# All attentions of a small vision tower: q, k and V of all tokens projected in one sweep and kept in SBUF, the next tile's scores issued ahead of this tile's turns

## The diff under test

q and k of all 1188 columns are projected first, in three chunks of 396 columns, into alternating PSUM banks, then V of all tiles; VectorE and ScalarE copy them to SBUF tiles that hold all tokens. The loop over the tiles then has only scores, turns and the products with V. The scores of tile t+1 are issued before the turns of tile t; p, the maxima and the sums have two buffers. Without `select` (L1, L2, at3) VectorE subtracts the row maximum from all scores in one instruction and ScalarE makes all 1296 exponentials of a row in one; the row sums come from a column of ones beside V (head width 17). ScalarE, no longer VectorE, copies the turned output. GpSimd's copy of the input tile is gone.

```diff
+            def even(pair):
+                return 2 * (pair % 4)
+            def odd(pair):
+                return 2 * (pair % 4) + 1
...
-                kt = sb(st, name + "_kt", [128, NQ, TW])
+                q_all = sb(st, name + "_q", [128, NQ, TP])
+                k_all = sb(st, name + "_k", [128, NQ, TP])
+                v_all = sb(st, name + "_v", [TW, NT, H, VW])
                 if rope:
-                    rot = sb(st, name + "_rot", [128, 4, NQ, TW])
-                vt = sb(st, name + "_vt", [TW, INNER])
-                p = sb(st, name + "_p", [TW, 4, 3, TW])
+                    rot = sb(st, name + "_rot", [128, 2, 2, BC])
+                p = sb(st, name + "_p", [TW, 2, 4, 3, TW])
                 pt = sb(st, name + "_pt", [TW, 4, 3, TW])
-                nmax = sb(st, name + "_nmax", [TW, 4, 3])
-                total = sb(st, name + "_total", [TW, H])
+                nmax = sb(st, name + "_nmax", [TW, 2, 4, 3])
+                total = sb(st, name + "_total", [TW, 2, H])
                 rtot = sb(st, name + "_rtot", [TW, H])
...
+                        def product(bank, w, i, cols):
+                            for k in range(KC):
+                                last = pe.matmul(ps[:, bank, :BC], w[:, k, i * 128:(i + 1) * 128], x[:, k, cols],
+                                                 start=k == 0, stop=k == KC - 1)
+                            return last
+                        def queries_and_keys(pair):
+                            c, rest = divmod(pair, QK_PAIRS // 3)
+                            i, cols = rest % NQ, slice(c * BC, (c + 1) * BC)
                             if rope:
+                                left, right = ((wq, rope[0]), (wk, rope[1]))[rest // NQ]
+                            else:
+                                left, right = wq, wk
+                            if pair >= 4:
+                                pe.wait_ge(even_filled.sem, even_filled.at(pair - 3))
+                            product(even(pair), left, i, cols).then_inc(even_made.sem, 1)
+                            if pair >= 4:
+                                pe.wait_ge(odd_filled.sem, odd_filled.at(pair - 3))
+                            product(odd(pair), right, i, cols).then_inc(odd_made.sem, 1)
...
+                        def value_side(bank, j, side):
+                            dst, t, columns = v_tile(j, side)
+                            width = columns.stop - columns.start
+                            for k in range(KC):
+                                last = pe.matmul(ps[:TW, bank, :width], x[:, k, t * TW:(t + 1) * TW], wv[:, k, columns],
+                                                 start=k == 0, stop=k == KC - 1 and not rope)
+                            if rope:
+                                last = pe.matmul(ps[:TW, bank, :width], ones_row[:, :TW], rope[4], start=False, stop=True)
+                            return last
...
+                            cols = slice(t * TW, (t + 1) * TW)
+                            if t:
+                                pe.wait_ge(scores_read.sem, scores_read.at(t))
                             if select is not None:
                                 for i in range(NQ):
+                                    pe.matmul(ps[:TW, 3, 3 * TW:4 * TW], q_all[:, i, cols], k_all[:, i, cols],
+                                              start=i == 0, stop=i == NQ - 1)
                             for head in range(H):
                                 chunk, r, b, s = place(head)
+                                pe.matmul(ps[:TW, b, s * TW:(s + 1) * TW], q_all[r:r + D, chunk, cols],
+                                          k_all[r:r + D, chunk, cols], start=s == 0, stop=False,
                                           skip_group_check=True)
                             for b in range(4):
                                 last = pe.matmul(ps[:TW, b, :3 * TW], ident_bf[:, :], mask, start=False, stop=True,
                                                  skip_group_check=True)
                             last.then_inc(scored.sem, 1)
-                        def values(t):
+                        def turn(t):
+                            pe.wait_ge(exped.sem, exped.at(t + 1))
+                            for g in range(3):
+                                if TURN_BANKS.index(TURN_BANKS[g]) < g:
+                                    pe.wait_ge(p_copied.sem, p_copied.at(3 * t + 1))
+                                for e in range(4 * g, 4 * g + 4):
+                                    last = pe.transpose(ps[:TW, TURN_BANKS[g], e % 4 * TW:(e % 4 + 1) * TW],
+                                                        p[:, t % 2, e // 3, e % 3, :], ident[:TW, :TW])
+                                last.then_inc(p_turned.sem, 1)
+                        def attend(t):
+                            if t:
                                 pe.wait_ge(o_copied.sem, o_copied.at(t))
...
                             last.then_inc(o_turned.sem, 1)
                         pe.wait_ge(loaded(group).sem, loaded(group).total)
-                        front(0)
-                        values(0)
-                        front(1)
-                        back(0, 2)
-                        values(1)
-                            front(t)
-                            back(t - 1, t + 1)
-                            values(t)
-                        back(NT - 1, NT)
+                        for pair in range(QK_PAIRS):
+                            queries_and_keys(pair)
+                        for j in range(V_PAIRS):
+                            values(j)
+                        pe.wait_ge(even_filled.sem, even_filled.at(all_pairs))
+                        pe.wait_ge(odd_filled.sem, odd_filled.at(odd_pairs))
+                        if rope:
+                            pe.wait_ge(rotated.sem, rotated.at(QK_PAIRS))
+                        scores(0)
+                        for t in range(NT):
+                            if t + 1 < NT:
+                                scores(t + 1)
+                            if t:
+                                turn_out(t - 1)
+                            turn(t)
+                            attend(t)
+                        turn_out(NT - 1)
                     @block.scalar
...
                         def exps(t):
+                            if select is None:
+                                act.wait_ge(scores_read.sem, scores_read.at(t + 1))
+                                act.activation(p[:, t % 2, :, :, :], p[:, t % 2, :, :, :], ACT.Exp).then_inc(exped.sem, 1)
+                            else:
+                                act.wait_ge(maxed.sem, maxed.at(t + 1))
+                                if t >= 2:
+                                    act.wait_ge(recip.sem, recip.at(t - 1))
...
+                        def copy_out(t):
+                            act.wait_ge(o_turned.sem, o_turned.at(t + 1))
+                            cols = slice(t * TW, (t + 1) * TW)
+                            if heads16:
+                                last = act.activation(out_t[:, :, cols],
+                                                      ps[:OP, 6, :OC * TW].rearrange("p (s t) -> p s t", t=TW), ACT.Copy)
+                            else:
+                                for b in range(2):
+                                    last = act.activation(out_t[:, 3 * b:3 * b + 3, cols],
+                                                          ps[:OP, 6 + b, :3 * TW].rearrange("p (s t) -> p s t", s=3),
+                                                          ACT.Copy)
+                            last.then_inc(o_copied.sem, 1)
...
+                        def shift(t):
+                            dve.wait_ge(scored.sem, scored.at(t + 1))
+                            dve.tensor_reduce(nmax[:, t % 2, :, :], tile_scores(), AX.X, ALU.max,
+                                              negate=True).then_inc(maxed.sem, 1)
+                            if t >= 2:
+                                dve.wait_ge(p_turned.sem, p_turned.at(3 * (t - 1)))
+                            dve.wait_ge(maxed.sem, maxed.at(t + 1))
+                            dve.tensor_tensor(p[:, t % 2, :, :, :], tile_scores(),
+                                              bc(nmax[:, t % 2, :, :].unsqueeze(3), [TW, 4, 3, TW]),
+                                              ALU.add).then_inc(scores_read.sem, 1)
...
+                        def choose(t):
+                            mine = p[:, t % 2, :, :, :]
+                            dve.wait_ge(scored.sem, scored.at(t + 1))
+                            dve.tensor_scalar(se[:, :], ps[:TW, 3, 3 * TW:4 * TW], -1.0 / H, None,
+                                              ALU.mult).then_inc(se_copied.sem, 1)
+                            for b in range(4):
+                                for s in range(3):
+                                    last = dve.max(m8[:, b, s, :], ps[:TW, b, s * TW:(s + 1) * TW])
```

(192 more changed lines are left out.)

137 lines of the change are left out of this document (27 added, 110 removed).

## The program it belongs to

```python
    h = _L0_tok_ref(x, L0_tok_g1, L0_tok_W, L0_tok_b, L0_tok_g2)
    h = h + _L0_attn_ref(_layernorm(h, axis=-1), L0_attn_w_qkv, L0_attn_scale, L0_attn_w_out, L0_attn_b_out)
...
    h = h + _L1_attn_ref(_layernorm(h, axis=-1), L1_attn_w_qkv, L1_attn_w_proj, L1_attn_b_proj)
...
        def _local_attn(x, w_qkv, w_proj, b_proj, num_heads=12):
            qkv = (x @ w_qkv).reshape(B, N, 3, H, D)
            q, k, v = (qkv[:, :, 0], qkv[:, :, 1], qkv[:, :, 2])
...
            scores = jnp.where(valid[None, :, None, :], scores, neg)
            p = jax.nn.softmax(scores, axis=-1)
            out = jnp.einsum('bnhw,bnwhd->bnhd', p, v_win)
            out = out.reshape(B, N, C)
            return out @ w_proj + b_proj
```

## The kernel as it stood

| what | value |
|---|---|
| measured time, median of 3 | 5055.81 us (5044.85 to 5059.83) |
| the profiled execution | 5040.59 us, span 5038.8 us |
| busy over the span: PE, DVE, ACT, POOL | 87%, 69%, 56%, 61% |
| L0: first and last start of a V product | 102.1 and 485.3 us |
| L1: first and last start of a V product | 740.2 and 933.7 us |
| L2: first and last start of a V product | 1049.2 and 1330.5 us |
| at3: first and last start of a V product | 1401.2 and 1594.7 us |
| L1, maxima over one tile's 1296 scores per row (DVE) | 1508 ns |
| L1, copy of 432 columns out of PSUM (ACT) | 531 ns |
| L0, DVE per instruction: max, shift, cap, maxima | 262, 829, 1508, 1503 ns |
| L1, time of a tile on ACT for the 12 exponentials | 793.35 to 797.46 us |

### Its profile

One profiled execution on the slowest core, in us unless ns is written; L12 is line 12 of the kernel. 1 busy time (PEld: TensorE's weight loads), 2 busy tenths in 40 slices (PEclk: granted clock), 3 DMA queues, 4 the chain that ended last, 5 costly groups with the idle time before them and its releaser, 6 DMA issues. The chain is left out here.

```text
span 5038.8 us, 49425 instructions
## 1 busy us (share of the span) xinstructions
PE 4381.1 (87%) x16564; PEld 2815.3 (56%) x16564; DVE 3462.6 (69%) x3688; ACT 2821.0 (56%) x5822; POOL 3067.5 (61%) x1599
## 2 busy tenths in 40 slices
PE   5767998888888889999999999999999999999978
PEld 4555457667677555555555555555555555555544
DVE  3443231122222189999999999999999999999971
ACT  1111112221222368777787777777777777787741
POOL 1000000000000079999999999999999999999970
PEclk7666895765555889999999999999999999999996
DMA  1000000000000023232232322323323233232210
GB/s 57 1 1 1 22 8 1 10 14 1 17 1 1 20 109 120 80 121 108 93 119 83 120 105 96 120 81 120 110 91 120 81 120 111 91 120 83 114 38 14
DMA packets 51735, 342.84 MB, mean 68 GB/s; under 512 B 19911, under 2 KB 29808, under 8 KB 34908
## 3 DMA queue, kind: packets, MB, share of 16 engines
q1 hardware_dynamic: 51484, 339.69, 18.3%
HBM read 336.42 MB, written 3.24 MB: 67 GB/s over the span
## 5 line engine op out<-in xcount | busy, mean ns | idle before, releaser
L1652 POOL TENSOR_TENSOR m_hid<-m_hid,m_bcs 128x864 f32<-128x864 f32 x1024 | 2039.4, 2023 | 18.6 <-DVE m_hid L1644 18.4
L1644 DVE TENSOR_TENSOR_SCAN m_hid<-ps,m_hid 128x864 f32<-128x864 f32 x1024 | 1944.4, 1941 | 24.1 <-ACT ps L1564 11.9
L1564 ACT ACTIVATE ps<-m_dt,m_a_neg 128x280 f32<-128x280 f32 x3072 | 1344.4, 484 | 560.3 <-DVE m_hid L1644 556.9
L1674 PE MATMUL ps<-m_hid,ident 128*128 128x512 f32 (+1 forms) x4096 | 1614.9, 535 | 46.8 <-POOL m_hid L1652 46.8
L1674 PEld LDWEIGHTS ps<-m_hid,ident 128*128 128x128 f32 x4096 | 774.0, 191 | 753.6 <-issue 524.1
L1630 POOL TENSOR_TENSOR m_hid<-m_dtu,m_bcs 128x864 f32<-128x864 f32 x512 | 1029.7, 2022 | 256.2 <-DVE m_dtu L1496 256.2
L262 POOL COPY at_xt<-xn 96x216 f32<-96x216 f32 x33 | 12.0, 363 | 1216.5 <-PE ps L316 536.1
L386 ACT ACTIVATE at_pt<-ps 108x432 f32<-108x432 f32 x132 | 68.9, 531 | 721.2 <-PE ps L331 717.4
L1570 PE MATMUL ps<-m_proj,ident 80*128 80x288 f32 x1024 | 344.1, 440 | 65.2 <-ACT m_dt L1485 29.7
L1570 PEld LDWEIGHTS ps<-m_proj,ident 80*128 80x128 f32 x1024 | 183.3, 198 | 235.0 <-issue 196.3
L1370 PE MATMUL ps<-m_hn,m_w_in 96*128 96x288 f32 (+2 forms) x1024 | 222.7, 372 | 61.3 <-DVE m_hid L1621 55.6
(11 more groups left out here) (258 smaller groups left out, 5223.6 us busy)
## 6 DMA issues: line engine op xcount, KB each, us to landing
m_bcs<-bc_rows SPq DMA_DIRECT2D x128, 2304.0 KB, 11.4
m_w_next<-in_m_w_scan SPq DMA_DIRECT2D x16, 313.5 KB, 6.3
m_w_in<-in_m_w_in SPq DMA_DIRECT2D x16, 288.0 KB, 3.4
m_w_gate<-in_m_w_in SPq DMA_DIRECT2D x16, 288.0 KB, 14.4
patches<-in_patches SPq DMA_DIRECT2D x6, 576.0 KB, 6.6
moe_w<-in_moe_w SPq DMA_DIRECT2D x2, 1296.0 KB, 10.8
f_w<-in_f_w SPq DMA_DIRECT2D x4, 576.0 KB, 4.4
bc_rows<-m_proj SPq DMA_DIRECT2D x64, 36.0 KB, 1.5
```

Of the source, the lines that this page charges most:

```text
L1564: last = act.activation(d[:, :, 1:], images(dt[:, Q % 2, j, :])[:, :, 1:], ACT.Exp, scale=a_neg[:, j, n:n + 1])
L1644: dve.tensor_tensor_scan(v, wide(DECAY + 2 * (n % 2)), v, 0.0, ALU.mult, ALU.add).then_inc(scanned.sem, 1)
L1652: pool.tensor_tensor(hid[:, n, :, :], hid[:, n, :, :], bc(bcs[:, Q % 2, ST + n:ST + n + 1, :], [128, JC, Q4]), ALU.mult).then_inc(read_out ...
L1674: last = pe.matmul(wide(YB)[:, lo:hi], ident[:, :], v[:, lo:hi], start=False, stop=n == ST - 1, skip_group_check=True)
```

## Forecast, written ahead of the run

TensorE was taken to bound the attentions, L0's loop shared with VectorE. Savings of 48 (L1), 48 (at3), 98 (L2) and 112 (L0) sum to 306 us off 5056: 4750 us predicted, between 4670 and 4840.

## Measured

The edit saved 10.0% of the run time.

The changed kernel took 4545.24 us (median of 4 executions, 4541.56 to 4553.69), the kernel before 5050.33 us beside it: a ratio of 0.9001, 95% interval 0.8979 to 0.9022. The profiled execution has a span of 4540.3 us for 5038.8. The forecast was 4750 us, with a range that ended at 4670: the direction was right, the size far too small.

A forecast was written before the change was run, and what follows sets the result against it.

The forecast's parts named there:

- TensorE bounds the attentions: In the attentions TensorE sets the time: busy 111.6 of 130 us between 730 and 860 us, granted clock 0.54.
- VectorE and ScalarE are hidden: Attention tile loop, head width 16: VectorE and ScalarE need under 4 us each per tile, hidden behind TensorE's about 10.5.
- I take 36 and 11: L1 and at3 sweep: q and k take 36 us (47 at half clock, 24 at full), V another 11.
- main uncertainty: TensorE's clock, named as the main uncertainty of the 4750 us forecast.
- About 10.5 us: TensorE per head-width-16 tile: scores and mask 2.8 us, turns, products with V, output's turn 0.6 us; 116 us for 11 tiles.
- waits for copies: Tile loop: the change removes the per-tile projections and nearly all waits for copies.
- two passes on VectorE: Head-width-16 tile: VectorE makes two passes of 1.5 us and the scaling, under 4 us, hidden.
- one long exponential: Head-width-16 tile: ScalarE makes one long exponential and four copies, under 4 us, hidden.
- L0's 15 us a tile: L0's loop between TensorE and VectorE: 5.4 us of scores, then 9 us until their banks are free; 165 us in all.
- The times of before: Attention stages before the change: L1 and at3 about 220 us each, L2 314, L0 407.
- the way to slower: Each tile's steps one after another, 17 us a tile, and half-clock sweeps give about 5110 us; chance of slower 0.02.

## Looking back

### Why the prediction missed

**The main cause of the 505 us** is the sweep, the projection of q, k and V of all tokens ahead of the tile loop. With the sweep added and the old loop kept, the kernel took 4696.85 us, 346 us less than before; the new loop brought 152 more. Most of what the sweep is worth hangs on its wide products. With q and k swept in products of 108 columns instead of 396, the kernel took 4740.78 us, 196 more; the narrow sweeps ran at a granted clock of 0.50 to 0.51, the wide ones at 0.92 to 1.00. If the two effects add up, 150 of the 346 us don't depend on the width. TensorE's waits for the copies of q, k and V, 123 us in the four stages before and nearly none after, are the largest part of it that the traces show.

**That TensorE bounds the attentions** was right in L1, L2 and at3: in L1 it was busy 180 of 209 us before the change, and all four stages shrank with its work. That VectorE and ScalarE are hidden there was right too: 39.9 and 36.3 us for eleven tiles of L1 after the change, under the 4 us a tile that the forecast allowed. In L0 VectorE was to share the bound: in the loop after it is busy 120 of 155 us, TensorE 116.

**"I take 36 and 11"** was the first failed step: the forecast put the sweep of q and k in L1 halfway between its prices at half and at full clock (47 and 24 us), and V at 11. Its reading of the clock was the 0.54 of the tile loop before. The sweep took 24.0 us, the price at full clock, and V 7.5. Sweeps and V together were put at about 302 us in the four stages (47 in L1, 47 in at3, 91 in L2, 117 in L0) and took 211 (31.3, 34.0, 67.3, 78.5): 91 us of the miss. Taking the clock as its main uncertainty was right, but these 91 us alone lead from 4750 to 4659, outside the range. The row to read was that of the stretch behind L0's loop in the kernel before, the output projection and the feed-forward layer, whose products of 384 columns ran at 0.92:

```profile
495.00:734.70 239.70, 226.96 (x729) 117.64 (x729) 72.52 (x112) 31.47 (x39) 0.00 (x0) 0.92 0.07 15
```

Of the 185 us between the narrow and the wide sweeps, about 40 would be there at full clock too (1584 products of 0.116 us, as the kernel before has them at full clock, for 432 of 0.333), and the other 145 are the clock.

**"About 10.5 us" a tile, "at half clock" all through**, was the second, and the bigger in us: loops and their ends were put at 552 us and took 436, 116 us of the miss. Two things are in it. The sum added the durations of groups, but a group starts before the one ahead of it has ended: from scores to scores a tile at half clock takes 9.3 us, not 10.5. And some tiles ran partly at full clock, down to 6.6 us. With the output turned right behind the products with V, that was gone: each tile of L1 waited 0.72 us more, all of them ran at half clock, and the stage took 147.5 us instead of 127.2.

**The loop's gain was credited to the wrong part.** The forecast spoke of waits for copies, two passes on VectorE and one long exponential. Of the 152 us, 112 come back when one thing is undone, that a tile's output is turned behind the next tile's scores, when VectorE has long scaled it: turned at once, the kernel took 4656.98 us. The single exponential gave nothing that the attentions' stages show. The remaining 40 us (double buffers, finer waits for the turned probabilities, the output's copy on ScalarE) were not taken apart.

**L0's 15 us a tile** was near: the loop took 155.7 us with its ends for 178, about 12.8 us a tile in its middle. **The times of before** were 23 us too high in sum, 220 for 209 in L1 the most, which hid a little of the miss. **Two sums don't come out of their terms**: twice 36 us, 11, 8 and the loop's 116 make 207 us for L2, and the forecast took 215; and the 5110 us of the way to slower can't be redone, since what L0 has in it isn't given. **The way to slower** itself, all steps of a tile one after another, didn't occur; the nearest to it, the loop of before behind the sweep, still ended at 4697.

The Trainium skill, page "TensorE: Matmul & The Clock Gate", section "HAM oscillation — how this bites in real kernels", ties the fall of the clock to idle gaps between products. The trace doesn't bear that out as the only reason: the narrow sweep had no gap at all and ran at 0.51, and in L1 before the change no wait between products was over 1.1 us, at 0.52. The measurement decides: here the shape of the products, or how often weights were loaded for them, counted as well.

### What to carry to other kernels

Price work that is moved at the clock of rows that have its new shape, not of the stage it is moved from: wide products in one stream ran at full clock, narrow ones at half, so a column of the sweep cost 2.35 times less when it was wide (1.98 ns a column at 108 columns and half clock, 0.84 at 396 and full) before any wait was counted. Where the clock can be at either of two levels, let the range reach to the sum at each of them. Put a product that waits for another engine's scaling or copy behind the next independent group, and look at waits under a microsecond too: in L1, 0.72 us a tile came together with the loss of every stretch at full clock. Add up starts to starts, not durations.

### What the runs showed of the hardware

TensorE's clock fell from full (0.112 us a product) to half (0.213) within a stream of 96x108 float32 products without any gap, two microseconds into it, and stayed there for the 108 us that were left; with 96x396 products it stayed at full for the 48 us of L2's sweep. The narrow stream had the weight loads busy all the time, the wide one 27 of 48 us. The loads may be the reason as well as the width.

In L2's V sweep products of 192 columns ran at full clock for six tiles, 8 us, and then at half, again without a gap (with the old loop behind the same sweep they fell after four tiles). Behind each tile stands a product of one row for the bias, which L1 doesn't have. TensorE's timeline of the changed kernel:

```profile
827.53 0.57 PE L308 MATMUL ps<-b2v,ones_row 1*108 1x192 f32 x2
828.03 1.21 PE L305 MATMUL ps<-w2v,xn 96*108 96x192 f32 x4
829.16 0.97 PE L308 MATMUL ps<-b2v,ones_row 1*108 1x192 f32 x2
830.06 1.62 PE L305 MATMUL ps<-w2v,xn 96*108 96x192 f32 x4
```

That the one-row product is the reason was not tried, and L1 is no proof of it: its V sweep stayed at full clock, but was over after 7.3 us. In L1's loop the clock that the trace grants went down within a tile: 1.00 during the scores (615.88 to 616.65), 0.50 during the turns (617.95 to 620.10), 0.96 during the products with V (620.10 to 622.50), with no gap between them.
